# An attention and expert kernel: the second score piece of a slot moved directly behind the first

**Profiler page.** The page is one execution under the profiler, slowest core; times in us unless marked ns, Lnnn a source line. Parts: engine busy times, 40 slices in busy tenths (PEclk is TensorE's granted clock), DMA queues, the critical chain, the costliest instruction groups (busy, mean ns, idle before and its releaser), DMA issues.

```text
span 464.0 us, 12765 instructions
## 1 busy us (share of the span) xinstructions
PE 421.7 (91%) x4938; PEld 327.2 (71%) x4938; DVE 347.5 (75%) x764; ACT 288.8 (62%) x554; POOL 320.0 (69%) x290
## 2 busy tenths in 40 slices
PE   7778799999999999999999999999656998899990
PEld 6655677777777777777677777777544786787870
DVE  1576688888888889888899988988315567777783
ACT  3577478787778777887777877887222244444430
POOL 2278676888678698896689978897802446847573
PEclk9999899999999999999999999999797899999996
DMA  7109579898867799888877999788266122232311
GB/s 178 49 14 149 114 134 144 134 139 165 157 137 149 127 137 160 150 161 172 162 114 116 137 190 173 150 165 163 53 136 138 47 80 81 71 110 87 117 53 45
DMA packets 178715, 57.52 MB, mean 124 GB/s; under 512 B 167040, under 2 KB 174208, under 8 KB 178464
## 3 DMA queue, kind: packets, MB, share of 16 engines
q1 hardware_dynamic: 178576, 56.18, 63.8%
q10 hardware_dynamic: 80, 0.52, 0.5%
HBM read 13.64 MB, written 1.11 MB: 32 GB/s over the span
## 4 chain that ended last, share of the span: by engine, by line
PE 68%; DVE 8%; ACT 6%; POOL 5%; issue 5%; SPq 4%; DMA 3%; POOLq 0%; DVEq 0%; ACTq 0%
PE ps_m L296 17%; PE ps_s L1004 14%; PE ps_s L296 9%; PE ps_z L296 5%; PE ps_y L1029 4%; PE ps_y L1032 3%; PE ps_y L1030 3%; PE ps_y L1031 3%; ACT p L602 3%; PE ps_m L1040 3%; PE ps_s L1009 3%; SPq L317 3%; DVE top_raw L772 3%; POOL acc L485 2%; DMA k_raw<-in_L_attn_K_dram 2%
## 5 line engine op out<-in xcount | busy, mean ns | idle before, releaser
L442 POOL TENSOR_TENSOR ph<-p,ph 128x896 f16<-128x896 f32 x64 | 120.1, 1899 | 52.3 <-ACT ph L617 36.5
L602 ACT ACTIVATE p<-ps_s,top 128x128 f32<-128x128 f32 (+3 forms) x256 | 117.7, 531 | 41.0 <-DVE top L777 41.0
L772 DVE TENSOR_REDUCE top_raw<-ps_s 128x2 f32<-128x256 f32 (+3 forms) x128 | 102.3, 820 | 20.9 <-PE ps_s L1009 20.5
L1004 PE MATMUL ps_s<-kt,qt 64*128 64x128 f32 (+3 forms) x768 | 91.9, 349 | 1.8 <-ACT p L602 0.9
L1029 PE MATMUL ps_y<-v,p_t 128*128 128x66 bf16 x640 | 83.7, 197 | 10.7 <-DVE y L796 10.7
L1030 PE MATMUL ps_y<-v,p_t 128*128 128x64 bf16 x640 | 83.1, 194 | 0.0
L1032 PE MATMUL ps_y<-v,p_t 128*128 128x66 bf16 x640 | 83.0, 195 | 0.0
L1031 PE MATMUL ps_y<-v,p_t 128*128 128x64 bf16 x640 | 82.9, 194 | 0.0
L1029 PEld LDWEIGHTS ps_y<-v,p_t 128*128 128x128 f16 x640 | 63.0, 98 | 23.3 <-issue 20.2
L1004 PEld LDWEIGHTS ps_s<-kt,qt 64*128 64x128 f32 x768 | 58.0, 187 | 27.8 <-issue 22.3
L485 POOL TENSOR_TENSOR acc<-acc,part_out 128x512 f32<-128x512 f32 x28 | 36.2, 1291 | 54.9 <-DVE part_out L848 54.6
(11 more groups left out here) (147 smaller groups left out, 850.7 us busy)
## 6 DMA issues: line engine op xcount, KB each, us to landing
c_row<-c_rows SPq DMA_DIRECT2D x32, 256.0 KB, 3.2
w_raw<-in_L_ffn_W_dram SPq DMA_DIRECT2D x12, 128.0 KB, 2.9
x_nat<-in_L_attn_x_dram SPq DMA_DIRECT2D x4, 256.0 KB, 4.1
p_t<-ph SPq DMA_TRANSPOSE x64, 5.5
out_dram<-x SPq DMA_DIRECT2D x3, 256.0 KB, 3.6
q_raw<-in_L_attn_Q_dram ACTq DMA_DIRECT2D x1, 512.0 KB, 6.0
k_raw<-in_L_attn_K_dram SPq DMA_DIRECT2D x1, 512.0 KB, 7.6
v_raw<-in_L_attn_V_dram SPq DMA_DIRECT2D x1, 512.0 KB, 5.3
```

Source lines behind the costliest of these rows:

```text
L442: pool.tensor_tensor(ph[:, n % 2, h, 1, cols], p[:, n % 2, h, cols], ph[:, n % 2, h, 0, cols], ALU.subtract).then_inc(lo_23, 1)
L602: nc.scalar.activation(p[:, n % 2, h, Q_AT[q]:Q_AT[q] + w], ps_s[:, (3 * n + k) % 2, h, S_AT[q]:S_AT[q] + w], ACT.Exp, bias=top[:, n % 2, ...
L772: nc.vector.tensor_reduce(top_raw[:, n % 2, q, :, 0], ps_s[:, (3 * n + k) % 2, :, S_AT[q]:S_AT[q] + w], AX.X, ALU.max, negate=True).then_i ...
L1004: nc.tensor.matmul(banks[h][:, S_AT[q]:S_AT[q] + w], qt[rows[h], n % 2, a, q * P:w], kt[rows[h], n % 2, c, 0:w], start=i == 0, stop=False)
```

**Starting point.**

| what | value |
|---|---|
| time, median of 3 runs | 465.26 us (464.56 to 466.67) |
| the profiled execution, its own time | 465.88 us |
| its span | 464.0 us |
| mean granted clock of TensorE, share of full speed | 0.965 |
| busy: PE, DVE, ACT, POOL | 421.7, 347.5, 288.8, 320.0 us |
| stretch 100 to 150 us (slots): PE, DVE, ACT, POOL busy | 49.96, 43.32, 39.02, 39.10 us of 50.00 |
| stretch 150 to 200 us (slots): the same | 49.14, 43.84, 38.79, 42.18 us of 50.00 |
| stretch 250 to 300 us (slots): the same | 49.99, 45.33, 40.16, 42.26 us of 50.00 |
| stretch 350 to 464 us (experts): the same | 96.08, 75.06, 41.03, 63.56 us of 114.00 |

**Computes.**

```python
x = L0_attn_x                                     # (4, 512, 128) f32
q = jnp.einsum('qdh,bcd->bhcq', Q, x) * sq        # 16 heads of 64
k = jnp.einsum('qdh,bcd->bhcq', K, x) * sq
v = jnp.einsum('vdh,bcd->bhcv', V, x) * sv
att = jnp.einsum('bhcq,bhCq->bhcC', q, k) / d_query
p = jax.nn.softmax(jnp.where(causal, att, -jnp.inf), axis=-1)
y = jnp.einsum('bhcC,bhCv->bhcv', p, v)
z = jnp.einsum('dvh,bhcv->bcd', W, y) * (math.sqrt(d_embed / d_value) / num_heads)
x = layernorm(x + z)
# experts: out = sum over the two chosen experts of gate * (relu(x @ W1[e]) @ W2[e])
x = layernorm(x + out)
```

**Modification.** In slots 3 to 31 TensorE computes the second score piece (query tile 2) directly behind the first, ahead of the projection q and of the first head's values; before, it came behind both. VectorE takes that piece's maxima right behind the late block of v, ahead of the low part of q and of the first normalisation of y; before, they came behind both. ScalarE's list is not touched.

```diff
@@ VectorE, in a slot @@
+                    if s >= 3:
+                        maxima(s, 1)
                     for use in q_uses(s):
                         low(use)
                     if s >= 3:
                         norm(s - 2, 0)
                     for use in MIDDLE.get(s, []):
                         low(use)
-                    maxima(s, 1)
+                    if s < 3:
+                        maxima(s, 1)
@@ TensorE, in a slot @@
                     scores(s, 0)
+                    if s >= 3:
+                        scores(s, 1)
                     for use in q_uses(s):
                         give(use)
                     if s >= 3:
                         values(s - 2, 0)
                     for use in MIDDLE.get(s, []):
                         give(use)
-                    scores(s, 1)
+                    if s < 3:
+                        scores(s, 1)
```

**Predicted.** The prediction took TensorE to set the pace in the slots. 29 slots growing by about 0.32 us give 9.3 us, plus 1 us for slots with less slack: 465.3 + 10.3 = 475.5 us, range 470 to 481 us.

**After the run.** The kernel now needs 2.5% more time.

| | before | after |
|---|---|---|
| time, median of 4 runs each | 465.97 us (464.56 to 468.70) | 477.41 us (476.24 to 480.61) |
| ratio, 95% interval | | 1.0249 (1.0179 to 1.0319) |
| the profiled execution, its own time and its span | 465.88, 464.0 us | 477.60, 475.7 us |
| mean granted clock of TensorE | 0.965 | 0.959 |
| start of slot 3 and of slot 31 in the span | 52.29, 314.94 us | 52.86, 327.49 us |

The change made the kernel slower by about 2.5%. All of it lies in slots 3 to 30: they took 262.65 us before and take 274.63 us, 11.98 us more. What lies ahead of slot 3 is 0.57 us longer, and what follows the start of slot 31 is 0.85 us shorter.

A forecast was written before the change was run, and what follows sets the result against it.

The forecast's parts named there:

- TensorE sets the pace, and a wait put into its list costs in full: In the slots TensorE's matmuls waited only twice, 1.7 us in all; what follows a later k is unchanged.
- The size of the wait in an ordinary slot: At projection k: q's low part ends at about 197.26, k starts near 197.33 instead of 197.01, about 0.32 us a slot.
- The saving: On TensorE, one exit from the half-height products and one entry fall away, about 0.2 us a slot.
- The allowance for the special slots: Slots where VectorE also has layer-norm statistics or takes x or z have less slack; 1 us added for them.
- The way to the other side: VectorE is done with q in time, only the saving counts: 29 x 0.2 = 6 us, giving 459 us; faster: chance 0.08.

**Why the slowdown was foreseen, and which terms were off.**

**The main cause.** From slot 3 on VectorE's maxima of the second score piece stand ahead of the low part of q (what VectorE keeps of q beside its rounded high part), and the projection k cannot start until that low part has freed the bank that q's product filled. This made an ordinary slot 9.48 us long instead of 9.17. With those two entries of VectorE's list swapped, and nothing else, the slot took 8.92 us and the kernel 466.06 us instead of 477.41. With one more reduction ahead of q's low part the slot took 10.33 us and the kernel 498.83 us.

**TensorE sets the pace, and a wait put into its list costs in full: right.** From the start of k to the next slot it was 4.66 us before and 4.68 us after, so nothing behind k made up for its late start.

**The size of the wait in an ordinary slot: right.** The prediction let k start 0.32 us later in a slot; it started 0.29 us later (4.80 instead of 4.51 us), and ordinary slots grew by 0.31 us. The sum was a chain on VectorE that does not depend on how early TensorE arrives: first maxima, v, second maxima, q's low part. That is why the time that TensorE saved did not show.

**The saving: there, and a little larger than said.** A slot has one change less from the full products (128 rows) to the half-height ones of the scores (64 rows), and one less back. The prediction put this exit and entry at 0.2 us a slot. With VectorE's order put back, and TensorE's move alone left, ordinary slots took 8.92 us instead of 9.17: 0.25 us. In the kernel after, the second piece starts 0.09 us after the start of the first's last mask products, where a full-height product starts 0.22 us after them (192.63 to 192.85 us). The Trainium skill, "TensorEngine Tiling (Array Packing)", section "Tiling Modes", says that changing the tiling mode drains TensorE, while changing the tile does not; the 0.22 and 0.09 us agree with it. Of the 0.25 us these two show 0.13. The entry shows about 0.09 more: in the kernel before, the second piece starts 0.12 us after the last product with the values, and those products follow each other by 0.03 us:

```profile
195.60 0.19 PE L1031 MATMUL ps_y<-v,p_t 128*128 128x64 bf16 x1
195.63 0.19 PE L1032 MATMUL ps_y<-v,p_t 128*128 128x66 bf16 x1
195.75 0.79 PE L1004 MATMUL ps_s<-kt,qt 64*128 64x384 f32 x6
```

**The allowance for the special slots: too small.** The prediction charged all 29 slots 0.32 us and added 1 us for slots that carry more: those in which VectorE has layer-norm statistics, or takes x (a later sequence's rows) or z (a finished sequence's attention result). By slots of the two profiled executions, in us:

| slots | before | after | more |
|---|---|---|---|
| 17 ordinary ones (4 to 10, 12, 14 to 18, 20, 22, 26, 28) | 9.15 to 9.19 each | 9.47 to 9.50 each | 5.27 |
| 11, 19, 27 (with z) | 9.66, 9.65, 9.66 | 10.36, 10.34, 10.35 | 2.08 |
| 13, 21 (with x) | 10.98, 10.97 | 13.07, 11.60 | 2.72 |
| 3 | 9.52 | 10.37 | 0.85 |
| 23, 24, 25, 29, 30 | 46.25 together | 47.31 together | 1.06 |

The 11 slots below the first line cost 6.71 us; the prediction had 11 x 0.32 + 1 = 4.5 us for them, 2.2 us too little. The traces show for them:

- In the slots with z, TensorE waits 0.8 us for `col`, ScalarE's copy of z. ScalarE's list is unchanged and begins with q, and q now comes behind the second piece: in slot 11 `col` starts 4.56 us into the slot (134.20 - 129.64), before 3.86 us (129.86 - 126.00). These slots took 10.36 us with TensorE's move alone as well, so this part comes from TensorE's half of the change, not from the maxima. ScalarE in slot 11, before and then after:

```profile
128.15 0.60 ACT L591 ACTIVATE qt<-ps_m 128x512 fp32r<-128x512 f32 x1 [0.87 <-PE ps_m L296]
129.86 0.63 ACT L648 ACTIVATE col<-ps_z 128x512 f32<-128x512 f32 x1
...
132.49 0.60 ACT L591 ACTIVATE qt<-ps_m 128x512 fp32r<-128x512 f32 x1 [1.57 <-PE ps_m L296]
134.20 0.62 ACT L648 ACTIVATE col<-ps_z 128x512 f32<-128x512 f32 x1
```

- In slots 13 and 21 x comes from the same list of ScalarE, and y takes q's bank. With TensorE's move alone ScalarE's copy of x starts 5.57 us into slot 13 (148.69 - 143.12), before 4.94 us (149.79 - 144.85). In the kernel after, both slots have the same waits, 0.5 us for q's low part and 1.2 us for x. Slot 21 grew by 0.63 us, and by as much with TensorE's move alone. Slot 13 took another 1.47 us, in a stretch of lower granted clock (below). That is most of the 2.2 us, and it is read from one execution; whether the others lost it too is not shown.
- In slots 23 and 29, which grew by 0.73 and 0.54 us, TensorE waits 0.7 and 0.5 us for q's low part. VectorE has more to do there ahead of the first maxima: a conversion of 1.67 us instead of 0.69 in slot 23, layer-norm statistics of 0.86 us in slot 29. The kernel before had the same work there (2.00 and 0.87 us) and no wait, so here the prediction's reason, less slack, holds. With TensorE's move alone the two took 9.39 and 8.90 us, without such a wait.
- Slot 3 has a wait of 0.3 us for q's low part, and starts at the lower clock in both kernels, for longer in the kernel after (granted clock 0.90 over the slot, before 0.96).

**The way to the other side: its condition came true in an experiment, its price was wrong.** The prediction said that without the wait the kernel would take 459 us, 29 slots at 0.2 us less. Both runs that took the wait away gave 466 us, the time before. With TensorE's move alone the 17 ordinary slots gained 3.8 us, and the slots with z and x gave back 2.1 and 1.3 us. So the late start of q on ScalarE, which the trace shows behind the waits in these slots, is a second cost of the change, and it took nearly all of the gain; no run took that cost away by itself. Another 0.5 us went in slot 3, at a granted clock of 0.88 instead of 0.96; that does not come from TensorE's order, which is the same in the run with q's low part put first, and there slot 3 took 8.92 us at 1.00. In that run slot 13 lost time to the clock instead (below).

**How the page before is to be read here.** It had TensorE busy for 49.99 of 50.00 us, and still 0.25 us a slot could be had from it. The Trainium skill, "Perfetto Trace Analysis", section "Identifying the Most-Contended Engine", warns that the busy share of matmuls is no good measure of how near the engine is to its peak, since they are pipelined; the trace agrees: the product work is the same at 9.17 and at 8.92 us a slot, and TensorE shows as busy for the whole of both.

**What to carry to other kernels.**

Before work is moved ahead on one engine, follow what it overtakes to whoever waits for that: here a low part that frees a bank ended 0.83 us before the product that needs the bank, and 1.05 us (194.01 to 195.06 us) were put ahead of it. With the 0.06 us from its end to that product this comes to 0.28 us, and the product came 0.29 us later. Add the chain up from its own start, not from the engine that waits, since an earlier arrival of that engine does not shorten it. Then price the slots that carry extra work one by one; they gave 6.71 of the 11.98 us here, 1.47 of it with the clock, and ate nearly all of the gain where the wait was gone.

**What was not expected of the hardware.**

The same wait met two outcomes of the clock. The kernel after, four stretches: slot 13 ahead of its waits, around them and behind them, then, from another view, all of slot 21 (from:to us, length, busy of PE, PEld, DVE, ACT, POOL, granted clock, DMA share, GB/s):

```profile
149.49:154.00 4.51, 4.48 (x78) 3.62 (x77) 4.34 (x12) 2.94 (x8) 3.58 (x2) 1.00 0.34 66
154.00:156.40 2.40, 0.66 (x4) 0.42 (x4) 1.70 (x5) 2.29 (x5) 2.32 (x4) 1.00 1.14 215
156.40:160.00 3.60, 3.60 (x30) 2.38 (x31) 1.32 (x2) 1.25 (x3) 1.17 (x1) 0.62 1.12 198
...
229.78:241.38 11.60, 9.83 (x141) 7.36 (x140) 9.08 (x21) 7.70 (x17) 7.06 (x5) 1.00 0.78 155
```

Behind 2.40 us in which TensorE was busy for 0.66 us, the granted clock of the next 3.60 us was 0.62 on average, so for a part of it TensorE ran at the lower of its two levels, 1.2 instead of 2.4 GHz; the six products of the third piece took 1.65 us there and 0.96 us elsewhere. In slot 21 the same waits left the clock at 1.00. With TensorE's move alone slot 13 had a wait of 1.8 us and kept 1.00; with q's low part put first it had the same wait and took 13.10 us at 0.87. With a second reduction ahead of q's low part the waits were 1.4 and 0.5 us in both slots, and both were at 0.87 (13.16 and 13.17 us). Waits of this size can cost nearly their own length again (1.47 us for 1.78 us), and the runs do not show what decides it.
